# Where the routing weights stand in the instruction streams of a round

## What was changed

Two pieces of work stand earlier in their engine's order within a round; no instruction is added or taken away, and TensorE's order is the same. On ScalarE the second routing exponential moves from behind `attn_act_z` of the second attention to behind `attn_act_rows`, ahead of the normalised rows of the last stage (L120). On VectorE `route_weights` moves from behind the statistics for the next routing (`measure(rn, ...)`) to right behind `weigh` of expert 3. `weight_rows` stays where it was.

```diff
@@ ScalarE, body @@
                 if attn1:
                     attn_act_rows(at1, a, i - 1)
+                if route:
+                    a.wait_ge(route_step, ROUTE * (i + 1) + 7)
+                    a.activation(pq[:, :, :], pd[:, :, :], ACT.Exp).then_inc(pq_ready, 1)
                 if pool and not last(i0):
                     need(a, p_xnT_done, i - 2)
                     norm_apply_act(pn, a, buf_tile(p_xn), x_tile(i - 2), i - 2)
...
                 if attn1:
                     attn_act_z(at1, a, i - 1)
-                if route:
-                    a.wait_ge(route_step, ROUTE * (i + 1) + 7)
-                    a.activation(pq[:, :, :], pd[:, :, :], ACT.Exp).then_inc(pq_ready, 1)
                 if pool:
                     pooled(i - 2)
@@ VectorE, body @@
                 if run:
                     weigh(n + 3, i, 3)
+                if route:
+                    route_weights(i + 1)
                 if attn0:
                     attn_dve_elu(at0, v, i + 2)
                 if run:
...
                 if live("route", i0, 1):
                     measure(rn, i + 2, at0["x_ready"], i + 3)
                 if route:
-                    route_weights(i + 1)
                     weight_rows(i + 1)
```

## The program it belongs to

```python
def _L0_ffn_ref(features, router_w1, ...):
    rh = jax.nn.relu(features @ router_w1 + router_b1)
    expert_logits = jax.nn.softmax(rh @ router_w2 + router_b2, axis=-1)
    top_w, top_i = jax.lax.top_k(expert_logits, TOP_K)      # TOP_K = 2 of 6
    routing_weights = jax.nn.softmax(top_w, axis=-1)
    h1 = jax.nn.relu(einsum('bsd,edh->bseh', features, expert_w1) + expert_b1)
    h2 = jax.nn.relu(einsum('bseh,ehf->bsef', h1, expert_w2) + expert_b2)
    expert_out = einsum('bsef,efo->bseo', h2, expert_w3) + expert_b3
    ...
    return jnp.sum(sel * routing_weights[..., None], axis=2)
x = x + _L0_gnn_ref(_layernorm(x), adj, ...)
x = x + _L0_ffn_ref(_layernorm(x), ...)
x = x + _L1_gnn_ref(_layernorm(x), adj, ...)
x = x + _L1_ffn_ref(_layernorm(x), ...)
```

## Baseline

| what | before |
|---|---|
| median of 3 runs | 764.93 us (764.13 to 765.67) |
| the profiled execution's own time, its span | 764.48 us, 762.7 us |
| TensorE matmul busy | 607.0 us, 80% |
| VectorE busy | 448.5 us, 59% |
| ScalarE busy | 408.3 us, 54% |
| GpSimd busy | 253.4 us, 33% |
| mean granted TensorE clock | 0.921 of full |
| chain that ended last | PE 65%, DVE 12%, ACT 9%, issue 8%, POOL 4% |

### Its profile

One profiled execution on the slowest core, in us unless ns is written; L12 is line 12 of the kernel. 1 busy time (PEld: TensorE's weight loads), 2 busy tenths in 40 slices (PEclk: granted clock), 3 DMA queues, 4 the chain that ended last, 5 costly groups with the idle time before them and its releaser, 6 DMA issues.

```text
span 762.7 us, 15258 instructions
## 1 busy us (share of the span) xinstructions
PE 607.0 (80%) x3969; PEld 489.7 (64%) x4001; DVE 448.5 (59%) x1632; ACT 408.3 (54%) x974; POOL 253.4 (33%) x477
## 2 busy tenths in 40 slices
PE   3358779797887978879797797968942699999993
PEld 2236566575665756657575575746631599999993
DVE  3356576686866768677576766765533144444445
ACT  1234455664755658456575665746641255555552
POOL 4312222341423324233232423322221034444444
PEclk9999999998998999899899989999955699999997
DMA  7304214034040320404214041121100454444421
GB/s 155 104 2 125 85 41 126 28 99 119 8 124 11 113 99 26 124 1 124 74 51 124 0 124 46 38 84 30 57 0 0 133 146 139 140 142 142 142 69 55
DMA packets 74598, 61.99 MB, mean 81 GB/s; under 512 B 7772, under 2 KB 62268, under 8 KB 74562
## 3 DMA queue, kind: packets, MB, share of 16 engines
q1 hardware_dynamic: 61344, 56.14, 24.6%
q10 hardware_dynamic: 13218, 5.42, 2.8%
HBM read 57.13 MB, written 4.41 MB: 81 GB/s over the span
## 4 chain that ended last, share of the span: by engine, by line
PE 65%; DVE 12%; ACT 9%; issue 8%; POOL 4%; DMA 1%; ACTq 0%; DVEq 0%; POOLq 0%; SPq 0%
PE bank L1297 13%; PE bank L1310 9%; PE bank L1474 4%; PE wide L240 4%; PE bank L1487 4%; PE wide L207 4%; PE wide L1487 4%; PE wide L1474 3%; DVE at_lk L300 3%; PE bank L1289 3%; PE bank L1290 3%; PE bank L1291 3%; PE wide L232 2%; ACT h L787 2%; ACT h L782 2%
## 5 line engine op out<-in xcount | busy, mean ns | idle before, releaser
L782 ACT ACTIVATE h<-bank,b 128x512 f32<-128x512 f32 x96 | 65.9, 687 | 125.6 <-PE bank L1297 125.3
L1297 PE MATMUL bank<-h,w 128*128 128x512 f32 x192 | 114.3, 680 | 5.1 <-ACT h L787 5.1
L1310 PE MATMUL bank<-w,h2w 128*128 128x128 f32 x768 | 109.6, 288 | 0.0
L1310 PEld LDWEIGHTS bank<-w,h2w 128*128 128x128 f32 x768 | 102.6, 204 | 4.3 <-issue 1.0
L996 DVE TENSOR_TENSOR h2w<-h,wide_w 128x512 f32<-128x512 f32 x96 | 65.6, 683 | 44.3 <-ACT h L782 43.3
L787 ACT ACTIVATE h<-bank,b 128x512 f32<-128x512 f32 x96 | 65.4, 681 | 41.4 <-PE bank L1291 41.2
L1289 PE MATMUL bank<-xnTh,w1h 128*128 128x512 f32 x96 | 76.6, 798 | 0.0
L1316 PE MATMUL wide<-ident,wgt 128*88 128x128 f32 x16 | 6.3, 393 | 72.7 <-DVE wgt L1053 72.7
L324 POOL TENSOR_TENSOR at_src<-at_wh,zero 128x8 bf16<-128x8 f32 x32 | 9.0, 280 | 128.9 <-DVE at_wh L292 128.9
L1316 PEld LDWEIGHTS wide<-ident,wgt 128*88 128x88 f32 x16 | 2.2, 138 | 76.6 <-DVE wgt L1053 76.6
L101 POOL TENSOR_TENSOR at_var_eps<-at_mean_var,eps 128x4 f32<-128x4 f32 x32 | 12.3, 385 | 108.0 <-DVE at_mean_var L94 108.0
(11 more groups left out here) (233 smaller groups left out, 1526.5 us busy)
## 6 DMA issues: line engine op xcount, KB each, us to landing
wide_w<-w_scratch SPq DMA_DIRECT2D x96, 256.0 KB, 4.3
mask<-in_L_ffn_W SPq DMA_DIRECT2D x128, 128.0 KB, 2.1
x<-in_x SPq DMA_DIRECT2D x16, 256.0 KB, 5.9
xin<-in_x SPq DMA_DIRECT2D x16, 256.0 KB, 6.0
adj_in<-in_adj SPq DMA_DIRECT2D x16, 256.0 KB, 6.3
out<-at_pr ACTq DMA_DIRECT2D x8, 256.0 KB, 3.0
out<-at_prT ACTq DMA_DIRECT2D x8, 256.0 KB, 2.7
W<-in_L_ffn_W SPq DMA_DIRECT2D x2, 512.0 KB
```

Source lines behind the costliest of these rows:

```text
L782: a.activation(h2[:, e % 2, :], b_h2[:, :], ACT.Relu, bias=b2[:, e:e + 1]).then_inc(h2_ready, 1)
L1297: pe.matmul(b_h2[:, :], w2[:, e, :], h1[:, e % 2, :], start=True, stop=True).then_inc(l2_done, 1)
L1310: last = pe.matmul(b_out[:, s], h2w[:, e % 2, s], w3[:, e, :], start=False, stop=(e == E0 - 1), skip_group_check=True)
```

## A guess before measuring

The prediction took in-order TensorE to bound the rounds, with one long stop in each at the routing weights' transpose. 15 full rounds x 5.7 us = 86 us, and 764.9 - 86 = 679 us, range 669 to 698.

## On the chip

The kernel now needs 11.6% less time.

| what | before | after |
|---|---|---|
| median | 765.3 us (764.13 to 766.58) | 676.3 us (675.55 to 679.33) |
| ratio | 1 | 0.8838, 95% interval 0.8806 to 0.8869 |
| span of the profiled execution | 762.7 us | 677.5 us |
| TensorE matmul busy | 607.0 us, 80% | 582.7 us, 86% |
| VectorE busy | 448.5 us, 59% | 442.6 us, 65% |

The kernel is 89 us faster. VectorE and ScalarE do the same work in less time. TensorE also does the same work, but is busy 24 us less, which goes with its higher clock. The execution that was profiled after took 679.33 us, the longest of the four, so differences of spans come to 85.2 us and not to 89.

A forecast was written before the change was run, and what follows sets the result against it.

The forecast's parts named there:

- the stop was ended by VectorE's order: TensorE's transpose of the routing weights: idle 4.54 us per round, ended by VectorE's late wgt, whose inputs were there long before.
- the new place has room: VectorE ahead of the attention's ELU: 1.0 us of moved work fits where it sits idle 1.25 us waiting for ScalarE.
- ScalarE's exponential wouldn't be in the way: ScalarE's moved routing exponential: its input pd is written at 330.5, some 3 us before VectorE asks for the weights.
- The way to a slower kernel: Exponential or VectorE steps wait over 5 us in their new place, delaying experts 4 and 5: some 770 us; slower 0.02.
- The clock's term: TensorE behind the stop runs slowly, matmul pair 1.98 us instead of 1.02; an unbroken stream saves 1.3 us per round.
- the first routing round counts little: First routing round: it has no experts and counts little, so the sum takes only 15 full rounds.
- 15 rounds x 5.7 us: Whole kernel: 15 full rounds each gain 5.7 us, 86 us in all.
- The new wait of 0.2 us per round: Second attention's exponential ends almost exactly when TensorE has finished the projection, so only some 0.2 us of new wait appears.
- the loads could give back part: Broadcast loads of the weights and load of x land only about half a microsecond ahead of use, possibly returning some gain.

## Review

### Why the prediction was right, and where its terms were off

**The main cause.** The kernel became faster because TensorE, which works in order, no longer stands for 4.5 us per round in front of the transpose of the routing weights while work behind it is ready. That idle time was 72.7 us over 16 rounds in the trace before and is 0.2 us after. The second part is the clock: behind the stops the granted clock of TensorE was about half (0.55 over 3.2 us in one round, 0.50 over 5.7 us in another), and without long stops it was 1.00. With nothing but TensorE's transpose put later in its own order, VectorE and ScalarE as before, the kernel took 698.9 us instead of 765.9 us. With the stop kept but filled by repeated matmuls it took 740.2 us: 25.7 us of the 89 us are the clock's.

**That the stop was ended by VectorE's order, and that the new place has room: right.** The prediction read that the inputs of the weights were there long before VectorE came to them at 339.77 us. The trace before shows the last of them, the rank and the exponential:

```profile
331.12 0.30 DVE L1035 TENSOR_REDUCE rank<-over 128x24 f32<-128x144 f32 x1
335.84 0.22 ACT L873 ACTIVATE pq<-pd 128x24 f32<-128x24 f32 x1
```

It also read that 1.0 us of work would fit into 1.25 us of idle time ahead of the ELU. After, the exponential ends at 282.4 us and the first of the four steps starts at 284.30; the idle time ahead of the ELU fell to 0.41 us; wgt is written 1.6 us before TensorE has finished the work ahead of its transpose.

**That ScalarE's exponential wouldn't be in the way: right, and needed.** The prediction moved it to where it is ready before VectorE asks. With the exponential left in its old place VectorE waited 2.5 us per round for it and the kernel took 707.3 us. With the exponential alone moved it took 767.2 us, with the same 72.7 us of idle time. The way to a slower kernel that the prediction named, a wait of over 5 us in the new place, didn't come up.

**The clock's term: right in kind, too small.** The prediction took 1.3 us per round, worked out from one round up to the weighted expert products. The filled stop gained 25.7 us, 1.7 us for each of the 15 stops that were filled, and in the middle rounds 32.3 - 30.4 = 1.9 us. The round that was read is a mild one. Two neighbouring rounds of the kernel before, by stretch (us, then busy and number of instructions for PE, PEld, DVE, ACT, POOL, then the granted clock, DMA share and GB/s):

```profile
303.42:306.50 3.08, 0.01 (x1) 0.00 (x0) 3.04 (x7) 1.41 (x9) 1.17 (x1) 1.00 0.00 0
307.00:308.08 1.08, 0.00 (x0) 0.00 (x0) 0.93 (x8) 0.00 (x0) 0.81 (x2) 0.50 0.00 0
308.08:313.80 5.72, 5.71 (x18) 4.38 (x19) 0.98 (x2) 2.73 (x7) 0.41 (x1) 0.50 0.35 100
336.17:340.83 4.66, 0.00 (x1) 0.01 (x1) 4.43 (x18) 1.41 (x9) 1.98 (x3) 1.00 0.00 0
341.12:344.40 3.28, 3.28 (x8) 1.95 (x8) 0.93 (x2) 0.77 (x2) 0.11 (x1) 0.50 0.04 13
```

In the first of them the clock fell while TensorE still stood, at about 307.0, and 5.7 us of work ran at half. In the second, which the prediction read, it fell 0.3 us after work had resumed, and 3.3 us of work ran at half. The two rounds took 32.75 and 31.93 us, against 30.38 us with the stop filled: 2.4 and 1.6 us for the clock, behind stops of the same 4.66 us. The page TensorE: Matmul & The Clock Gate of the Trainium skill, part 1 (The HAM clock gate), has two states, 1.2 GHz after idling and 2.4 GHz when busy, and none between; the rows agree, with 0.50 and 1.00 in stretches that lie wholly in one state and 0.55 where one holds the change.

**That the first routing round counts little: wrong, by about 5 us.** The transpose comes at 53.9 us there instead of 58.7 us: its stop was 5.00 us, as long as the others, and the time of nearly the whole of it was gained.

**15 rounds x 5.7 us: near the middle rounds, too much on average.** The prediction's own terms, 4.54 us for the stop and 1.3 for the clock less 0.2 of new wait, add up to 5.6 us and not 5.7; with that the forecast would have been about 680 us. A middle round gained 32.3 - 26.3 = 6.0 us (the new round was foretold as 26.9 us and is 26.3), but from the first to the last transpose it is (469.8 - 387.8) / 15 = 5.5 us, since the rounds at both ends have less (the last stop was only 1.84 us). The sum over the spans is 4.8 + 82.0 - 1.6 (the part behind the last transpose, which grew from 234.1 to 235.7 us) = 85.2 us, and that is 762.7 - 677.5.

**The new wait of 0.2 us per round: too small.** The prediction had the second attention's exponential ending almost exactly when TensorE is done with the work ahead of it. In a middle round of the kernel after, TensorE is idle for 0.47 us in front of the transposes of the probabilities (L232) and for 0.23 us in front of the aggregation (L240), and before it had neither wait in the round that was read. In all, the idle time there grew from 10.4 to 16.7 us and from 2.9 to 7.5 us, 11 us together, where the sum had 3. This agrees with the whole: the stops were 72.7 us and the clock 25.7 us, 98.4 us together, and 89.0 us were gained (85.2 us in the spans), so 9 to 13 us came back as new waits.

**That the loads could give back part: right for x, and small.** The prediction had the broadcast loads and the load of x landing half a microsecond before their use, in words and not in its sum. The broadcast loads were waited for once, 1.9 us. The load of x landed too late in 12 rounds, by 1.14 us in one middle round; issued 1.4 us sooner it gave 4.1 us, 672.2 us instead of 676.3 us.

So the mechanism was right, and that 679 us came so close to 676.3 us is partly luck: the clock's term and the first round were too small, which made the forecast gain too small, while the new wait was too small and all 15 rounds were taken at the gain of a middle one, which made it too large.

### What to carry to other kernels

Look for the in-order engine that stops once per round with its next work ready, and ask which instruction it waits for could have been done earlier from its inputs; here 1.0 us of small work moved mostly into a gap of 1.25 us that its engine had anyway. When the producer can't move, move the consumer: one transpose put later gave 67 of the 89 us. Stops of 4.66 us on TensorE cost more than themselves here; count the slow stretch behind the stop from more than one round, as it was 1.6 us in one and 2.4 us in the next. With TensorE 96% and VectorE 86% busy in a round, the share of a line in the chain of waits told little of what its removal brings (13% there, 0.6% gained).

### What the runs showed of the hardware that wasn't expected

Where the granted clock falls differs from round to round, though the stop is always 4.66 us: in one it reads 1.00 all through the stop (336.17 to 340.83) and 0.50 only once work is there again, in the round before it fell to 0.50 a microsecond before the stop ended. So the idle stretch alone doesn't show the loss. Nor is the record of the clock complete: from 58.70 to 66.00 us, behind the first stop, it reads 1.00, but the pair of matmuls of the experts' second layer that starts at 61.98 takes 1.91 us, as long as at half the clock elsewhere (1.98) and not 1.02. Read it together with the durations. Stops of 1.3 us (transpose later) and 1.1 us (VectorE's move alone) per round left the granted clock at 1.00 over the whole round; those of 4.66 us did not. And matmuls whose results are thrown away paid: 75 more of them (4150 matmul instructions on the page instead of the 4000 of the kernel after, as each takes two passes) made the kernel 3.3% faster.
